# The selective scan of a Mamba Mixer, reordered: u D on TensorE, the gate read out of PSUM, dt corrected ahead of its logarithm, C spread by DMA, one conv tap per scan

### What is the reference?

```python
def _mamba(x, W_in, conv_w, conv_b, W_x, W_dt, b_dt, A_log, D_skip, W_out):
    xz = x @ W_in.T
    xi, z = (xz[..., :d_inner], xz[..., d_inner:])
    xc = causal_depthwise_conv(xi, conv_w)            # 4 taps
    u = jax.nn.silu(xc + conv_b)
    x_dbl = u @ W_x.T
    dt = jax.nn.softplus(x_dbl[..., :dt_rank] @ W_dt.T + b_dt)
    Bs = x_dbl[..., dt_rank:dt_rank + D_STATE]
    Cs = x_dbl[..., dt_rank + D_STATE:]
    A = -jnp.exp(A_log)
    def step(h, inp):
        dt_t, B_t, C_t, u_t = inp
        dA = jnp.exp(dt_t[..., None] * A)
        h = dA * h + (dt_t * u_t)[..., None] * B_t[:, None, :]
        return (h, jnp.einsum('bdn,bn->bd', h, C_t))
    ...
    y = ys + u * D_skip
    return y * jax.nn.silu(z) @ W_out.T
...
xm = m(x1) + x1 * s1 + (m(x2) + x2 * s2)
```

### What does the change do?

- u D is no longer added by VectorE. TensorE multiplies u by a diagonal matrix of D into y_bank ahead of the sums, which then all accumulate.
- The gate was a GpSimd product of y in SBUF. Now VectorE multiplies y_bank by the gate as it reads PSUM, in the place of the u D operation. ScalarE's SiLU waited for the gate's y; now its first two wait for u D of the tile before, and the two of the gate for the gated y.
- dt was relu + ln - correction in two GpSimd operations after the logarithm. Now GpSimd subtracts the correction from relu as soon as the correction is there, ScalarE writes the logarithm to the PSUM banks of the front, and VectorE adds the two. TensorE's output projection, which writes one of those banks, waits for dt too.
- C was spread over partitions by four TensorE products and four ScalarE copies per tile. Now ScalarE's queue issues four broadcasting DMAs per tile from x_dbl. The four DMAs for each block of dt_rep become one.
- The conv taps were issued in pairs at n = 25, 26, 28 and 29; now there is one at each n from 24 to 31. Other operations of the front move by one to three places.

```diff
@@ -321,8 +323,8 @@
         prepared = s.sem("prepared")
         a_ready = s.sem("a_ready")
         block = ctx.enter_context(nc.Block())
-        BT, C_AT, T_AT = 0, (1, 2, 5, 6), (3, 4)
-        MISC = 7
+        BT, T_AT = 0, (1, 2)
+        MISC = 3
         STEPS = 13
...
@@ -342,16 +344,15 @@
                 for k in range(BLOCKS_OF_32):
                     if not first:
                         sp.wait_ge(decayed, GROUPS * U - BLOCKS_OF_32 + k + 1)
-                    for part in range(PARTS):
-                        sp.dma_start(dt_rep[32 * part:32 * (part + 1), k],
-                                     dt_dram[32 * k:32 * (k + 1)]).then_inc(dt_loaded[k], 16)
+                    src = dt_dram[32 * k:32 * (k + 1)].unsqueeze(0).to_broadcast([PARTS, 32, NT])
+                    sp.dma_start(dt_rep[:, k], src).then_inc(dt_loaded[k], 16)
 
             spread_dt(0, first=True)
             with loop(mybir.EngineType.SP) as i:
                 for q in range(4):
                     spread_dt(4 * i + (q + 1))
             for k in range(BLOCKS_OF_32):
-                sp.wait_ge(dt_loaded[k], 64 * (4 * PAIRS + 1))
+                sp.wait_ge(dt_loaded[k], 16 * (4 * PAIRS + 1))
 
...
@@ -385,11 +386,10 @@
                 nc.tensor.matmul(front[:, 1], w["x"][:, 1], u[:, q % 2, 1], start=False,
                                  stop=True).then_inc(fronted, 1)
 
-            def front_dt(V):
+            def front_dt(V, half):
                 pe.wait_ge(front_step, STEPS * V + 6)
-                for half in range(2):
-                    nc.tensor.matmul(front[:, half], w["dt"][:, half * C:(half + 1) * C], x_dbl[:],
-                                     start=True, stop=True).then_inc(fronted, 1)
+                nc.tensor.matmul(front[:, half], w["dt"][:, half * C:(half + 1) * C], x_dbl[:],
+                                 start=True, stop=True).then_inc(fronted, 1)
 
             def turn_b(V):
                 pe.wait_ge(front_step, STEPS * V + 6)
@@ -397,10 +397,6 @@
                     mm = nc.tensor.transpose(misc[:, C * t:C * (t + 1)], x_dbl[:, C * t:C * (t + 1)],
                                              consts["ident"][:])
                 mm.then_inc(misc_made, 1)
-
-            def spread_c(V, j):
-                pe.wait_ge(misc_read, MISC * V + C_AT[j] + 1)
-                nc.tensor.matmul(misc[:], w["spread_c"][:, j], x_dbl[:], start=True, stop=True).then_inc(misc_made, 1)
 
             def turn_dtu(V, half):
                 pe.wait_ge(misc_read, MISC * V + T_AT[half] + 1)
@@ -422,14 +418,18 @@
                                              prod[:, j % 2, t, k].rearrange("p n c -> p (n c)"), consts["ident"][:])
                 mm.then_inc(injected, 1)
 
+            def skip_u(U, q, half):
+                if half == 0:
+                    pe.wait_ge(gated, U + 1)
+                nc.tensor.matmul(y_bank[:, half], w["d"][:, half], u[:, q % 2, half], start=True, stop=False,
+                                 skip_group_check=True).then_inc(skipped, 1)
+
             def add_up(U, b):
                 j, half = b // 2, b % 2
                 pe.wait_ge(weighed, 16 * U + (16 + 2 * b + 2))
-                if j == 0:
-                    pe.wait_ge(y_ready, U + 2)
                 for k in range(PARTS):
                     mm = nc.tensor.matmul(y_bank[32 * k:32 * (k + 1), half], w["sum_sel"][:],
-                                          h[:, PARTS * (b % 3) + k], start=(j == 0), stop=(j == QUADS - 1),
+                                          h[:, PARTS * (b % 3) + k], start=False, stop=(j == QUADS - 1),
                                           skip_group_check=True)
                 mm.then_inc(summed, 1)
 
@@ -437,6 +437,7 @@
 
                 pe.wait_ge(gated, U + 1)
                 pe.wait_ge(corrected, V + 1)
+                pe.wait_ge(dt_ready, V + 1)
                 nc.tensor.matmul(front[:, 0], w["out"][:, 0], y[:, 0], start=True, stop=False)
                 nc.tensor.matmul(front[:, 0], w["out"][:, 1], y[:, 1], start=False,
                                  stop=True).then_inc(out_ready, 1)
...
@@ -475,37 +474,31 @@
                             make_inject(U, n + 2)
                         else:
                             make_inject(V, n + 2 - GROUPS)
-                        if n == 1:
-                            spread_c(U, 3)
                         if n == 3:
                             add_up(4 * i + (q - 1), 7)
-                        if n == 5:
+                        if n == 4:
                             front_z(V, vq, 0)
-                        if n == 8:
+                        if n in (5, 6):
+                            skip_u(U, q, n - 5)
+                        if n == 7:
                             front_z(V, vq, 1)
                         if n == 9:
                             front_x(V, vq)
-                        if n == 10:
+                        if n == 11:
                             turn_b(V)
-                            front_dt(V)
+                        if n in (11, 12):
+                            front_dt(V, n - 11)
                         if n % 4 == 3 and n >= 7:
                             add_up(U, n // 4 - 1)
                         if n == 17:
                             out_proj(U, V)
-                        if n == 15:
-                            spread_c(V, 0)
-                        if n == 19:
-                            spread_c(V, 1)
                         if n in (21, 22):
                             turn_dtu(V, n - 21)
-                        if n == 24:
+                        if n == 22:
                             front_order(wi, 4 * i + (q + 2), wq)
-                        if n in (25, 26):
-                            front_conv(4 * i + (q + 2), wq, 0, range(2 * (n - 25), 2 * (n - 25) + 2))
-                        if n == 26:
-                            spread_c(V, 2)
-                        if n in (28, 29):
-                            front_conv(4 * i + (q + 2), wq, 1, range(2 * (n - 28), 2 * (n - 28) + 2))
+                        if n >= 24:
+                            half, tap = (n - 24) // TAPS, n % TAPS
+                            front_conv(4 * i + (q + 2), wq, half, (tap,))
...
@@ -522,9 +515,10 @@
 
             def act_silu(V, q, first=False):
                 if not first:
-                    act.wait_ge(y_ready, V + 1)
-                    act.wait_ge(gated, V)
+                    act.wait_ge(skipped, 2 * V - 1)
                 for k in range(4):
+                    if k == 2 and not first:
+                        act.wait_ge(gated, V)
                     act.wait_ge(fronted, 8 * V + 2 + k)
                     bias = w["conv_b"][:, k:k + 1] if k < 2 else 0.0
                     src = (front[:, 0], front[:, 1], misc[:], front[:, 0])[k]
@@ -534,7 +528,8 @@
             def act_x(V, first=False):
                 act.wait_ge(fronted, 8 * V + 6)
                 if not first:
-                    act.wait_ge(misc_made, MISC * V)
+                    for j in range(QUADS):
+                        act.wait_ge(c_loaded[j], 16 * V)
                 nc.scalar.activation(x_dbl[:], front[:, 1], ACT.Copy).then_inc(front_step, 1)
 
             def act_b(V, q):
@@ -560,14 +555,15 @@
                     act.wait_ge(misc_made, MISC * V - MISC + T_AT[1] + 1)
                 nc.scalar.activation(dtu[:], front[:], ACT.Identity, bias=1.0).then_inc(front_step, 1)
 
+            def spread_c(V, j):
+                act.wait_ge(front_step, STEPS * V + 6)
+                act.wait_ge(weighed, 16 * V + (4 * j + 4))
+                src = x_dbl[STATES + PARTS * j:STATES + PARTS * (j + 1)].unsqueeze(1).to_broadcast([PARTS, 32, NT])
+                nc.scalar.dma_start(c_rep[:, j], src).then_inc(c_loaded[j], 16)
+
             def act_ln(V):
                 act.wait_ge(corrected, V + 1)
-                nc.scalar.activation(dtu[:], dtu[:], ACT.Ln).then_inc(front_step, 1)
-
-            def copy_c(V, j):
-                act.wait_ge(misc_made, MISC * V + C_AT[j] + 1)
-                act.wait_ge(weighed, 16 * V + (4 * j + 4))
-                nc.scalar.activation(c_rep[:, j], misc[:], ACT.Copy).then_inc(misc_read, 1)
+                nc.scalar.activation(front[:], dtu[:], ACT.Ln).then_inc(front_step, 1)
 
...
@@ -624,33 +619,33 @@
                             make_decay(U, n + LEAD)
                         else:
                             make_decay(V, n + LEAD - GROUPS)
+                        if n in (23, 24):
+                            copy_dtu(V, n - 23)
                         for a in ACT_STEPS[n % 8]:
                             if n < 24:
                                 make_prod(U, q, n // 8 + 1, ON_ACT[a])
                             else:
                                 make_prod(V, vq, 0, ON_ACT[a])
-                        if n == 4:
-                            copy_c(U, 3)
-                        if n == 7:
+                        if n == 5:
```

(116 more changed lines are left out.)

### What does the profiler show before the change?

One profiled execution on the slowest core, in us unless ns is written; L12 is line 12 of the kernel. 1 busy time (PEld: TensorE's weight loads), 2 busy tenths in 40 slices (PEclk: granted clock), 3 DMA queues, 4 the chain that ended last, 5 costly groups with the idle time before them and its releaser, 6 DMA issues. The chain is left out here.

```text
span 8792.9 us, 158809 instructions
## 1 busy us (share of the span) xinstructions
PE 7002.5 (80%) x54781; PEld 4747.5 (54%) x54798; DVE 5196.1 (59%) x6101; ACT 4582.5 (52%) x7879; POOL 3484.8 (40%) x2280
## 2 busy tenths in 40 slices
PE   5677777666667777677776898999976899999997
PEld 2333333333333333333333445999953688888884
DVE  4777777777777777777776685111143444444443
ACT  4777777776777777777765212333321333333331
POOL 1777777777777777777775000000000000000000
PEclk8989999999999998889988999999998899999998
DMA  1111111111111111111111000000005311111116
GB/s 59 37 40 39 41 39 37 37 37 37 37 37 37 37 36 37 37 40 40 39 40 63 5 0 11 0 0 0 0 4 193 111 47 48 47 47 48 50 47 175
DMA packets 292176, 376.46 MB, mean 43 GB/s; under 512 B 59104, under 2 KB 190944, under 8 KB 287648
## 3 DMA queue, kind: packets, MB, share of 16 engines
q1 hardware_dynamic: 291776, 371.64, 13.6%
HBM read 257.70 MB, written 113.77 MB: 42 GB/s over the span
## 5 line engine op out<-in xcount | busy, mean ns | idle before, releaser
L699 DVE TENSOR_TENSOR_SCAN mamba_h<-mamba_decay,mamba_carry,mamba_inject 128x512 f32<-128x512 f32 x2048 | 2513.0, 1264 | 715.7 <-PE mamba_inject L421 473.6
L802 POOL TENSOR_TENSOR mamba_h<-mamba_h,mamba_c_rep 128x1024 f32<-128x1024 f32 x1024 | 2473.6, 2416 | 80.2
L421 PE MATMUL mamba_inject<-sb_ident,mamba_prod 128*128 128x128 f32 x8200 | 1371.1, 298 | 976.0 <-DVE mamba_h L699 876.1
L421 PEld LDWEIGHTS mamba_inject<-sb_ident,mamba_prod 128*128 128x128 f32 x8200 | 1008.3, 151 | 1979.7 <-DVE mamba_h L699 1381.1
L595 ACT ACTIVATE mamba_decay<-mamba_dt_rep,sb_a_log 128x512 f32<-128x512 f32 x2052 | 1438.5, 713 | 815.8 <-DVE mamba_h L699 813.4
L1808 DVE COPY spectral_g<-spectral_g_bank 128x1024 f32<-128x1024 f32 x512 | 627.2, 1225 | 920.2 <-PE spectral_g_bank L1789 920.2
L1789 PE MATMUL spectral_g_bank<-spectral_phi,m_stack 96*128 96x128 f32 x8192 | 1028.8, 279 | 24.9 <-DMA spectral_phi<-phi_hat 24.9
L1789 PEld LDWEIGHTS spectral_g_bank<-spectral_phi,m_stack 96*128 96x128 f32 x8192 | 956.2, 192 | 137.5 <-issue 137.5
L1164 PE MATMUL sweep_bank<-sweep_run,sb_sweep 128*128 128x128 f32 x9000 | 1008.7, 274 | 16.5 <-DVE sweep_run L1181 16.5
L1164 PEld LDWEIGHTS sweep_bank<-sweep_run,sb_sweep 128*128 128x128 f32 x9000 | 1007.9, 191 | 17.3 <-DVE sweep_run L1181 17.3
L587 ACT ACTIVATE mamba_prod<-mamba_dtu_t,mamba_b_t 128x256 f32<-128x256 f32 x2056 | 966.6, 494 | 0.0
(11 more groups left out here) (250 smaller groups left out, 7361.0 us busy)
## 6 DMA issues: line engine op xcount, KB each, us to landing
mamba_dt_rep<-dt_kept SPq DMA_DIRECT2D x2080, 64.0 KB, 1.9
dt_kept<-mamba_dt SPq DMA_DIRECT2D x65, 512.0 KB, 2.8
spectral_y_t<-y_within SPq DMA_DIRECT2D x33, 512.0 KB, 3.3
yhat<-spectral_z SPq DMA_DIRECT2D x33, 512.0 KB, 3.9
y_within<-spectral_y SPq DMA_DIRECT2D x520, 32.0 KB
uhat<-forward_out SPq DMA_DIRECT2D x8, 2048.0 KB, 7.6
spectral_a<-uhat SPq DMA_DIRECT2D x32, 512.0 KB, 3.9
inverse_rows<-yhat SPq DMA_DIRECT2D x8, 2048.0 KB, 11.7
```

What stands on the lines that cost most here:

```text
L421: mm = nc.tensor.transpose(inject[:, n % 3, C * t:C * (t + 1)], prod[:, j % 2, t, k].rearrange("p n c -> p (n c)"), consts["ident"][:])
L699: nc.vector.tensor_tensor_scan(h[:, PARTS * (b % 3) + k], decay[:, n % DECAYS], inject[:, n % 3], carry[:, v, n:n + 1], ALU.mult, ALU.add) ...
L802: nc.gpsimd.tensor_tensor(h[:, at:at + 2], h[:, at:at + 2], c_rep[:, j].unsqueeze(1).to_broadcast([C, 2, NT]), ALU.mult).then_inc(weighed, 1)
```

### How fast was the old version?

| | before |
|---|---|
| median of 3 runs | 8792.8 us (8792.09 to 8801.96) |
| the profiled execution | 8794.78 us, span 8792.9 us |
| granted TensorE clock, mean | 0.934 |
| PE busy | 7002.5 us (80%) |
| DVE busy | 5196.1 us (59%) |
| ACT busy | 4582.5 us (52%) |
| POOL busy | 3484.8 us (40%) |
| first and last scan start | 178.2 and 4759.5 us |

### What happened to the run time?

Change in run time: +0.24%.

The kernel takes 8814.8 us after the change (8809.3 to 8823.5, 12 runs) against 8793.7 us before (8787.6 to 8802.0, 12 runs): 1.0024 of the time before, 95% interval 1.0015 to 1.0033. It is slower by about 21 us, where 320 us less were forecast. The profiled execution has a span of 8812.2 us at a mean clock of 0.922.

What follows compares the result with a forecast made beforehand. VectorE was taken to set the order in the Mixer stage; per tile 3.7 + 3.0 + 0.7 - 1.2 - 1.2 = 5.0 us saved, times 64 tiles = 320 us, giving 8475 us, between 8300 and 8680.

Steps and rivals of the forecast that it cites:

- the term for C: TensorE and ScalarE, each tile: C products (5.0 us) and copies (2.3 us) leave; 0.7 us saved credited after output projection's wait.
- strongest case for a slower kernel: C broadcast issues hold ScalarE, denser conv taps delay injections: 7 us per tile against 5 saved, 8920 us; slower 0.09.
- waits of VectorE for dt and the correction: VectorE, each tile: GpSimd subtracts while ScalarE takes the logarithm, so the dt wait mostly goes, about 3.7 us saved.
- waits of scans for injections: SiLU without the gate, C off the engines: Scans, each tile: SiLU no longer waits 4.4 us for the gate, 3.0 us credited; C's products and copies leaving, 0.7.
- VectorE's addition: VectorE, each tile: a new addition of 1024 columns, as long as the correction, adds 1.2 us.
- wait for the sums at the turn of a tile: Turn of each tile: one conv tap between the injection and the last sum adds 1.2 us.
- the waits for dt and for the gate: VectorE's dt wait mostly goes, 3.7 us saved per tile; ScalarE's SiLU wait for the gate goes, 3 us credited.
- the tap at the turn of a tile: TensorE: one conv tap of two passes before the last sum that the next tile waits for, 1.2 us added.
- the credit of 0.7: Each tile: 0.7 us saved by C's products and copies leaving, allowing for the output projection's wait for dt.

### Why was the prediction wrong?

**The main cause.** The change moved two transfers onto the same few DMA engines, and one of them, dt_rep, came late behind the other, C. dt_rep (dt spread over the partitions, which ScalarE's decays read) became one broadcasting DMA per block, and C four more from SBUF per tile, each with a leading dimension of 4. With the four separate dt_rep DMAs put back and all else as changed, the kernel took 8638.6 us against 8814.8: 176 us, 2.75 us per tile. With only C put back on TensorE and ScalarE it took 8660.8 us, and with both put back 8658.7. The single dt_rep DMA put into the kernel before changed nothing (0.9999, interval 0.9990 to 1.0009). So neither the one DMA nor the C broadcasts cost the gain by themselves.

**How it works, by the trace.** While these DMAs run, the mean share of the 16 DMA engines stays at 0.24 to 0.26, about four engines. It is 0.23 to 0.24 when a C broadcast runs by itself, 0.26 when dt_rep does, and still 0.26 when both do, from 2060 to 2062 us, at 51 GB/s: so they are the same four. dt_rep alone moves at 100 GB/s there, which is 2.6 us for 256 KB and 8 x 2.6 = 21 us per tile. A C broadcast, read from only 4 partitions, costs 34 engine-us by the page's shares, or 8.6 us on four engines; the one that ran by itself, at 25 GB/s, took about 10 us, from 2071 to 2081. Four of them are 34 to 40 us per tile. Together with dt_rep that is an estimated 55 to 61 of the tile's 71.6 us.

One C broadcast, issued at 2029.67, holds the four engines until about 2040, and the dt_rep loads issued from 2031.32 on reach their 100 GB/s only then; the next, issued at 2052.60, slows the last dt_rep blocks from 2058 on, and these are the ones that ScalarE waits for.

The Trainium skill, "DMA: Bandwidth & Descriptors", "Rules for kernel authors", says that an outermost dimension below 16, such as a leading broadcast of c copies, confines a DMA to at most c engines; the share of 0.24 to 0.26 here agrees with c = 4. The same page, "Issuing engines are not separate DMA queues", says that DMAs of different issuing engines run on the same 16 DMA engines; that ScalarE's C broadcasts delay SyncE's dt_rep agrees. No run laid either transfer out over more engines, so how much of the loss that would have given back is not shown.

The prologue shows C's broadcasts in the way of another transfer. Three of them are issued there from 152.59 us on, and the store of dt to DRAM, out of which dt_rep is loaded, at 156.27. SyncE waited 19.4 us for that store to land, where it was 2.4 us before, and could issue the first dt_rep load only at 176.02 us, against 161.81. That does not take the single dt_rep DMA: with four of them the wait was 19.3 us. ScalarE stands still meanwhile, after its last product, before the first decay. From ScalarE's timeline of the changed kernel, and below it who waited for the store, 140 to 200 us (total, times, longest):

```profile
163.89 3.29 ACT L583 ACTIVATE mamba_prod<-mamba_dtu_t,mamba_b_t 128x256 f32<-128x256 f32 x8
186.93 1.28 ACT L591 ACT_TABLE_LOAD   x1 [19.75 <-issue]
188.22 0.72 ACT L591 ACTIVATE mamba_decay<-mamba_dt_rep,sb_a_log 128x512 f32<-128x512 f32 x1
```

```profile
SPq L348 <- DMA dt_kept<-mamba_dt: 19.4, 1, 19.4
```

The first scan starts at 189.1 us against 178.2 before, at 184.8 with four dt_rep DMAs, and at 173.6 with C back on TensorE. These 10.9 us are about half of the 21 us by which the kernel got slower; from the first scan to the last it took 4585.6 us against 4581.3.

**The step that failed** is the term for C. The prediction took C's products and copies off TensorE and ScalarE and credited 0.7 us per tile for it, as if the transfers that replace them cost nothing. It had looked at the DMAs as issues alone: its strongest case for a slower kernel had each hold ScalarE for over 1 us. The issue took 0.55 us. How long the transfers run, on how many engines and beside what, was not in the sum; it was worth 2.75 us per tile. Out of the way of a single dt_rep DMA, C by DMA gained 20 us, 0.3 us per tile. This step is half of the miss: 5.0 us saved per tile were forecast and 0.3 lost, and the other half lies in the terms below.

**The other terms**, by comparing the kernel before with the run with four dt_rep DMAs, both over 2000 to 3000 us (14.0 and 14.4 tiles):

| per tile | predicted | measured |
|---|---|---|
| waits of VectorE for dt and the correction | 3.7 saved | (84.7 / 14.0) - (11.8 / 14.4) = 5.2 saved |
| waits of scans for injections: SiLU without the gate, C off the engines | 3.7 saved | (97.2 / 14.0) - (59.0 / 14.4) = 2.8 saved |
| VectorE's addition | 1.2 added | 1.22 added |
| wait for the sums at the turn of a tile | 1.2 added | (81.9 / 14.4) - (51.5 / 14.0) = 2.0 added |
| VectorE's products, 8 per tile, 1762 ns each against 1502 | not in the sum | 2.1 added |
| wait of a product for dt u turned | not in the sum | 12.3 / 14.4 = 0.9 added |
| sum | 5.0 saved | 1.8 saved |

The period fell by 71.6 - 69.1 = 2.5 us (first to last scan 4419.9 us over 64 tiles, 4581.3 before); the rows leave 0.7 us of it unexplained, of which the wait for the carry is 0.3. So the other mechanisms that the prediction named were right: the waits for dt and for the gate did go, and the tap at the turn of a tile did cost. Even without the collision of the DMAs, though, the gain was half of the forecast: 155 us against 320. The waits for the sums were put too low, and VectorE's products, which run longer, were not in the sum.

The conv taps now stand one at each of the last eight places of a tile, so that one comes right before the last sum of the tile, which the next tile's first scan waits for. TensorE's and VectorE's timeline of the changed kernel:

```profile
2053.77 0.65 PE L417 MATMUL mamba_inject<-sb_ident,mamba_prod 128*128 128x128 f32 x4 [3.14 <-ACT mamba_prod L583]
2054.26 1.02 PE L369 MATMUL mamba_front<-mamba_x_in,sb_conv_w 128*128 128x512 f32 x2
2055.12 0.60 PE L417 MATMUL mamba_inject<-sb_ident,mamba_prod 128*128 128x128 f32 x4
...
2055.65 1.07 PE L431 MATMUL mamba_y_bank<-mamba_h,sb_sum_sel 128*32 128x512 f32 x8
...
2057.43 1.28 DVE L699 TENSOR_TENSOR_SCAN mamba_h<-mamba_decay,mamba_carry,mamba_inject 128x512 f32<-128x512 f32 x1 [4.95 <-PE mamba_y_bank L431]
```

The tap (1.02 us) stands between two injections ahead of the sum, and the wait is 4.95 us against 3.71 before: 1.24 us longer. In the next tile it is 6.21 us. With the taps in pairs again, beside four dt_rep DMAs, the two waits seen were 3.71 and 3.31 us, and the kernel took 8585.3 us against 8638.6.

The output projection's wait for dt was only hinted at in the prediction, inside the credit of 0.7. In the changed kernel TensorE stands 105.7 us in 1000 for it, 7.6 us per tile, and the scan after it waited 1.7 to 2.5 us for its injection in the four tiles looked at. With the projection two places later, beside four dt_rep DMAs, the kernel took 8591.4 us against 8638.6. The two moves were not run together.

### What carries over to other kernels?

A DMA that takes work from an engine has a cost of its own: count its bytes against the DMA engines it can use, and add what else is in flight when it lands, above all a load that another engine waits for. A change to a DMA that is harmless alone can be costly beside a second one, so undo such parts one at a time and together. A wait that is taken away buys only what the next wait behind it leaves, so after each one look again at which comes last. Here, with four dt_rep DMAs, the waits for dt_rep were 16 us in 1000; with the taps in pairs or the projection later, which made the tile shorter, they were 70 and 76.

### What did the runs show of the hardware?

A product of VectorE with two SBUF operands takes 1.20 us alone and up to 2.70 us beside a GpSimd multiplication. From the timeline of the changed kernel:

```profile
2019.43 2.35 POOL L801 TENSOR_TENSOR mamba_h<-mamba_h,mamba_c_rep 128x1024 f32<-128x1024 f32 x1
...
2020.17 2.70 DVE L689 TENSOR_TENSOR mamba_prod<-mamba_dtu_t,mamba_b_t 128x1024 f32<-128x1024 f32 x1
```

The product starts 0.74 us into the multiplication and ends 2.70 us later; 2.35 - 0.74 = 1.61 us of waiting and 1.20 of work make 2.8. It goes the other way too: GpSimd's carry, 0.19 us elsewhere, took 1.17 us at 2029.14 in the kernel before, beside a product that VectorE had begun at 2028.74. The Trainium skill, "SBUF — State Buffer", "SBUF: two separate sides", says that a VectorE operation with two SBUF inputs and a GpSimd operation that reads SBUF hold a shared pair of ports in turn, each for a whole instruction, and these durations agree. The products took 1502 ns in the mean before, 1599 in the changed kernel and 1762 with four dt_rep DMAs; of 2.2 us and more were 14 of 112, 19 of 112 and 30 of 116. So more of them fell beside a multiplication. The change took 5.7 us of work off GpSimd and made the tile shorter; which of these moved them was not tried.

Reading 32 copies of each of 4 partitions of SBUF was slow as well: 25 to 26 GB/s from 2032 to 2040 us, where a C broadcast ran by itself, against 100 GB/s for dt_rep from DRAM at the same share of the DMA engines. That it is the few source partitions and not SBUF itself was not tried.
